# A fused scan and expert kernel: first normalisation's shift, row evictions, first-best and set-up in another order

## The chip, the cores and the metric

The kernel runs on one core of one Trainium2 chip. A core has five engines with in-order instruction streams of their own: TensorE (PE) for matrix products and transposes, VectorE (DVE), ScalarE (ACT), GpSimd (POOL) and SyncE (SP), which here only starts transfers. They meet through semaphores: an instruction waits until a counter has reached a value. The metric is the device time of one execution in microseconds (us); lower is better.

## The reference, cut to what matters

Two layers over 64 sequences of 64 tokens with 256 channels, each added to its input:

```python
x = x + wkv(w, u, k=layernorm(x), v=ctx)        # a scan over the 64 tokens of a sequence
x = x + ffn(layernorm(x), router_w, gate_w, up_w, down_w)

def step(carry, kv_t):                          # of wkv, per channel, without its rescaling
    p, q = carry
    y = (p + exp(u + k_t) * v_t) / (q + exp(u + k_t))
    p, q = exp(w) * p + exp(k_t) * v_t, exp(w) * q + exp(k_t)

logits = x @ router_w.T                         # 8 experts, the best two
expert, weight = best of logits, its share in the softmax of the best two
out = weight * (silu(x @ gate_w[expert].T) * (x @ up_w[expert].T)) @ down_w[expert].T
```

`layernorm` takes off the mean and divides by sqrt(variance + 1e-5). Each token goes to its best expert only.

## The kernel before, in words

The 4096 tokens are cut into 8 blocks of 512 (`BLOCKS`), a block being 8 whole sequences and 4 tiles of 128 tokens (`JT`). The first layer needs channels on the partitions, the second needs tokens there. So a block passes through this pipeline, each stage one step later than the one before; `step(t, s)` of every engine names in its order what it does in step s, with `back(t, n, 2)` the block of n steps ago. All has two buffers, `h` = 0 or 1.

- Stage 0, block s. SyncE has loaded its rows (`load_rows`). VectorE: `stats1` (`six`, `mv`: mean and variance of each row, L854, L858). ScalarE: `ln1`, `get_rstd1`. VectorE: `shift1`, which makes `nmr` = -mean * rstd (L865). Then `normalise`: ScalarE does tiles 0 to 2 (L543), GpSimd tile 3 (`normalise_last`, L403). TensorE: `to_channels`, eight transposes into two banks (L691), called *columns* in the prediction.
- Stage 1, block s-1. ScalarE: `exp_k` (`ek`, L489), `exp_ku` (`eb`, L494). VectorE: the scans `sk` of `ek` and `sv` of `ev` (L874, two of each). GpSimd: `weigh`, `ev` = `ek` * ctx (L371).
- Stage 2, block s-2. GpSimd: `denominator` (L393). ScalarE: `log_den`, `invert` (L502, L508), the reciprocal by logarithm. TensorE: `read_out`, two products for each half of the channels, from `ev` and `sv` (L679, L680). VectorE: `divide` (`yt`, L884). GpSimd: `residual` (`x2t`, L383).
- Stage 3, block s-3. TensorE: `logits` (L654, 16 small products) and `rows(t, 0)`, `rows(t, 1)`, which transpose two tiles each back to tokens (L669). Both halves use bank 2; ScalarE evicts each with `evacuate` (L469), and the second half of the transposes waits for the first eviction (`rows_read`).
- Stage 4, block s-4. VectorE: `keep_logits`, and `stats2`, the statistics of the second normalisation (L913, L917). ScalarE: `ln2`, `rstd2`. SyncE: `store` of the rows to a scratch in memory.

Blocks 0 to 7 are in stage 0 in steps 0 to 7, so rows are transposed and evicted in steps 3 to 10. Steps 3 to 7 have both. TensorE's order in such a step is `read_out`, `logits`, rows 0, columns, rows 1. ScalarE's is the exponentials of stages 1 and 2, `normalise`, `ln2`, eviction 0, `rstd2`, eviction 1.

Set-up work stands between the first steps: `setup_bonus` and `exp_wu` (exp of w and u), `setup_decay` (the decay row of the scans in two banks), `setup_router` (a diagonal `diag` that `read_out` needs, three casts of constants, the router's centred weights `rwc`), and `keep_router`, whose copy `rwt` TensorE waits for before step 3.

Behind the block loop `first_best` finds each token's best expert from all the logits, first for 24 of the 32 tiles and then for 8. Two products with 0/1 matrices (L714, L715) rank the tokens, and VectorE works out each token's slot: `upto` (L981), a chain of small instructions down to `lo_b` (L996), then `at_hi`, `num_hi` and `at_lo` (L999 to L1006; GpSimd makes two shares of `at_lo`, L426, as soon as `lo_b` is there). A product turns these into the list of tokens of each expert (`id_ready`). With the list GpSimd gathers rows by expert, in 39 tiles of 128, and the expert part runs over these tiles to the end.

Of the kernel before, what the change touches and what calls it, by code (L numbers as in the profile page):

```python
# [17 lines left out]
P = 128  # L18
# [4 lines left out]
BLOCKS = TOK // NB  # L23
JT = NB // P
SEQ = NB // T
NT = TOK // P
# [42 lines left out]
def build(nc, x, x_t, ctx_t, w, u, router, gate_up_t, down_t, consts, out):  # L69
# [3 lines left out]
    with ctx:  # L73
# [140 lines left out]
        x_in, xt_in, v_in, rows_out = (sems(n, 2) for n in ("x_in", "xt_in", "v_in", "rows_out"))  # L214
        six1_ready, mv1_ready, lnv1_ready, rstd1_ready, nmr1_ready, xn_ready = (sems(n, 2) for n in (
# [100 lines left out]
        def _(sp):  # L316
            def load_rows(t):
                i, h = t
                wait(sp, xn_ready[h], 2 * i)
                sp.dma_start(xr[h][:, :, :], x_v[:, 2 * i + h]).then_inc(x_in[h], 16)  # L320
# [35 lines left out]
            load_rows((0, 0))  # L356
# [6 lines left out]
        def _(pool):  # L363
# [32 lines left out]
            def normalise_last(t):  # L396

                i, h = t
                wait(pool, x_in[h], 16 * (i + 1))
                wait(pool, nmr1_ready[h], i + 1)  # L400
                wait(pool, kt_ready[h], 2 * i)
                j = JT - 1
                nc.gpsimd.tensor_scalar(xn[h][:, j, :], xr[h][:, j, :], rstd1[h][:, j:j + 1], nmr1[h][:, j:j + 1],  # L403
                                        ALU.mult, ALU.add).then_inc(xn_ready[h], 1)
# [52 lines left out]
        def _(act):  # L457
            act.dma_start(kc[:, :], consts).then_inc(const_in, 16)
            act.dma_start(wu[:, 0, :], w).then_inc(wu_in, 16)
            act.dma_start(wu[:, 1, :], u).then_inc(wu_in, 16)  # L460
            act.dma_start(rw[:, :], router).then_inc(rw_in, 16)
# [75 lines left out]
            def normalise(t):  # L537
                i, h = t
                wait(act, x_in[h], 16 * (i + 1))
                wait(act, nmr1_ready[h], i + 1)  # L540
                wait(act, kt_ready[h], 2 * i)
                for j in range(JT - 1):
                    last = nc.scalar.activation(xn[h][:, j, :], xr[h][:, j, :], ACT.Identity,  # L543
                                                bias=nmr1[h][:, j:j + 1], scale=rstd1[h][:, j:j + 1])
                last.then_inc(xn_ready[h], 1)

            def step(t, s):
# [24 lines left out]
                if active(s, 0):  # L572
                    normalise(t)
# [7 lines left out]
                if active(s, 3):  # L581
                    evacuate(before3, 1)
                if not early:
                    ln2(before4)
                    rstd2(before4)

            act.wait_ge(const_in, 16)
# [3 lines left out]
            exp_wu()  # L591
# [45 lines left out]
        def _(pe):  # L637
# [56 lines left out]
            def step(t, s):  # L694
                if active(s, 2):
                    read_out(back(t, 2, 2))
                if active(s, 3):
                    logits(back(t, 3, 2))
                    rows(back(t, 3, 2), 0)
                if active(s, 0):  # L700
                    to_channels(t)
                if active(s, 3):
                    rows(back(t, 3, 2), 1)
# [109 lines left out]
        def _(dve):  # L813
# [15 lines left out]

            def setup_router():  # L830
# [8 lines left out]
                vec.tensor_copy(order_b[:, :], kc[:, K_ORDER:K_ORDER + P])  # L839
                vec.tensor_copy(iota_b[:, :], kc[:, K_IOTA:K_IOTA + P])  # L840
                vec.tensor_copy(tile_b[:, :], kc[:, K_TILE:K_TILE + NT])
# [7 lines left out]
            def stats1(t):  # L849
                i, h = t  # L850
                wait(dve, x_in[h], 16 * (i + 1))
                wait(dve, xn_ready[h], 2 * i)
                for j in range(JT):
                    last = vec.bn_stats(six1[h][:, j, :], xr[h][:, j, :])  # L854
# [52 lines left out]
            def stats2(t):  # L907

                i, h = t
                for j in range(JT):  # L910
                    if j % 2 == 0:
                        wait(dve, rows_read[h], 2 * i + j // 2 + 1)
                    last = vec.bn_stats(six2[h][:, j, :], row[h][:, j, 0:C])  # L913
                last.then_inc(six2_ready[h], 1)
                wait_apart(dve, six2_ready[h], i + 1)
                for j in range(JT):
                    last = vec.bn_aggr(row[h][:, j, MEAN:RSTD + 1], six2[h][:, j, :])  # L917
                last.then_inc(mv2_ready[h], 1)

# [19 lines left out]
            def step(t, s):  # L939
# [5 lines left out]
                if active(s, 0):  # L945
                    shift1(t)
                if s == BLOCKS + 1:
                    for h in range(2):
                        dve.wait_ge(logit_read[h], BLOCKS // 2 - 1)
                    first_best(0, NT - 2 * JT)  # L950
                if active(s, 1):
                    scan(back(t, 1, 2), sk, ek, ek_ready, sk_ready)
                if active(s, 2):
                    divide(back(t, 2, 2))
                if active(s, 1):
                    scan(back(t, 1, 2), sv, ev, ev_ready, sv_ready)

            stats1((0, 0))
            shift1((0, 0))
            setup_bonus()  # L960
            setup_decay()
            dve.wait_ge(decay_ready, 1)
            run_blocks(step, 1, 2)
            setup_router()
            run_blocks(step, 2, 3)
# [5 lines left out]
            keep_logits(late)  # L971
            stats2(late)
            keep_logits(final)
            dve.wait_ge(logit_read[0], BLOCKS // 2)
            dve.wait_ge(logit_read[1], BLOCKS // 2)
            first_best(NT - 2 * JT, NT)
            stats2(final)
# [19 lines left out]
                                     op0=ALU.mult, op1=ALU.add).then_inc(lo_ready, 1)  # L997
            per_tile = [P, NT, TILES]
# [108 lines left out]
```

## Time and profile before

| | us |
|---|---|
| median of 3 runs | 236.6 |
| lowest and highest | 236.25, 237.54 |
| profiled execution | 236.46 |
| its span | 234.4 |
| PE busy in the span | 176.5 |
| DVE busy | 171.0 |
| POOL busy | 146.1 |
| ACT busy | 104.1 |

The span runs from the first to the last instruction of the profiled execution. The shares of busy time are means over parts of different kind. The block loop takes the first 97 us or so, the ranking follows until about 120 us, and the expert part takes the rest. On the page's chain of work that ended last, the pieces up to 75 us are nearly all VectorE's; from 124 us on they are TensorE's products and GpSimd's gathers and scatters. The change touches nothing behind the ranking.

How rows of a timeline read: start in the span, duration, engine, line, operation, what is written from what, shape, how many were merged, and in brackets how long the engine had been idle before and who released it. Two merged rows in a row can overlap a little, since the next instruction starts before the modelled end of the one before.

### The profile page before, as it was taken

The page shows a single profiled execution, that of the slowest core. Times are in us where ns is not written, and L with a number is a line of the kernel's source. Part 1 is how long each engine was busy: PE and PEld are TensorE (multiplying, and loading weights), DVE is VectorE, ACT ScalarE, POOL GpSimd, SP SyncE. Part 2 cuts the span into 40 slices and gives each one's busy share as a digit, 9 for nine tenths or more (in the row PEclk, how much of TensorE's full clock was granted, in tenths as well). Part 3 has the DMA queues.
Part 4 walks back from the last instruction along what each step waited for, and adds up shares of the span by engine and source line. Part 5 has one row for each costly group of instructions (what it writes and reads, how often), then busy time and mean ns, then how long its engine had stood idle before and what let it go on. Part 6 is the DMA issues. An engine that isn't in the chain of part 4 may idle for free.

```text
span 234.4 us, 3706 instructions
## 1 busy us (share of the span) xinstructions
PE 176.5 (75%) x824; PEld 124.3 (53%) x825; DVE 171.0 (73%) x511; ACT 104.1 (44%) x271; POOL 146.1 (62%) x144
## 2 busy tenths in 40 slices
PE   0224888697969789840308999999999999999930
PEld 0212346566665565730205777777777776776720
DVE  0589889999999999779943676766677665865630
ACT  2563877958769676233502333333323333232200
POOL 1085397695959695204446377777777777777550
PEclk9999999977967997755555999999999999999985
DMA  6469185776977356214013133333323233333200
GB/s 199 142 235 325 37 299 173 254 230 238 281 250 253 117 183 184 93 44 145 3 36 103 47 97 109 93 100 94 107 91 112 73 114 91 112 79 99 70 11 0
DMA packets 20679, 31.19 MB, mean 133 GB/s; under 512 B 2510, under 2 KB 14294, under 8 KB 20664
## 3 DMA queue, kind: packets, MB, share of 16 engines
q1 hardware_dynamic: 16472, 21.27, 27.3%
q0 software_dynamic: 3744, 9.51, 13.8%
q10 hardware_dynamic: 448, 0.23, 0.5%
q8 instruction: 6, 0.10, 0.2%
q14 instruction: 9, 0.07, 0.1%
HBM read 22.45 MB, written 9.47 MB: 136 GB/s over the span
## 4 chain that ended last, share of the span: by engine, by line
DVE 33%; PE 23%; issue 16%; POOL 12%; DMA 6%; ACT 5%; POOLq 1%; DVEq 1%; ACTq 0%
PE bank L765 11%; POOL shared L436 7%; DVE sv L874 6%; PE bank L785 6%; DVE six L854 5%; DMA shared<-x_rows,get_id 4%; DVE sk L874 4%; POOL out L442 4%; DVE yt L884 3%; DVE six L913 3%; PE bank L741 2%; DMA shared<-x 2%; DVE at_lo L1006 2%; ACT eb L508 2%; DVE nmr L865 2%
## 5 line engine op out<-in xcount | busy, mean ns | idle before, releaser
L765 PE MATMUL bank<-wgu,ngt 128*128 x156 | 54.3, 471 | 0.1
L442 POOL DMA_INDIRECT out<-ob,put_id x39 | 39.7, 1018 | 18.2 <-issue 11.7
L436 POOL DMA_INDIRECT shared<-x_rows,get_id x39 | 38.1, 977 | 17.9 <-issue 9.8
L785 PE MATMUL bank<-wdn,hht 88*128 x156 | 40.1, 380 | 0.0
L613 ACT ACTIVATE ngt<-bank 128x256 f32<-128x256 f32 x39 | 15.0, 384 | 41.5 <-PE bank L741 41.5
L1032 DVE TENSOR_SCALAR ng<-shared 128x256 f32 (+1 forms) x39 | 19.0, 488 | 19.7 <-DMA shared<-x_rows,get_id 19.1
L765 PEld LDWEIGHTS bank<-wgu,ngt 128*128 128x128 f32 x156 | 27.1, 193 | 9.6 <-issue 1.5
L691 PE MATMUL bank<-kc,shared 128*128 128x128 f32 x64 | 13.1, 371 | 22.2 <-ACT shared L543 22.2
L383 POOL TENSOR_TENSOR x2t<-yt,shared 128x512 f32<-128x512 f32 x15 | 18.8, 1272 | 16.0 <-DVE yt L884 16.0
L785 PEld LDWEIGHTS bank<-wdn,hht 88*128 88x128 f32 x156 | 26.5, 190 | 2.4 <-issue 0.2
L620 ACT ACTIVATE sg<-bank 128x176 f32<-128x176 f32 x39 | 12.4, 317 | 34.3 <-PE bank L765 34.3
L1043 DVE TENSOR_TENSOR hh<-bank,sg 128x176 f32<-128x176 f32 x39 | 13.1, 335 | 16.6 <-ACT sg L620 16.5
L691 PEld LDWEIGHTS bank<-kc,shared 128*128 128x128 f32 x64 | 10.4, 192 | 24.2 <-ACT shared L543 14.6
L371 POOL TENSOR_TENSOR ev<-shared 128x512 f32<-128x512 f32 x16 | 20.1, 1278 | 3.3 <-ACT shared L489 3.3
L679 PE MATMUL bank<-ev,diag 128*128 128x512 f32 x32 | 20.3, 718 | 2.1 <-DVE sv L874 1.1
L741 PE MATMUL bank<-kc,ng 128*128 128x128 f32 x78 | 15.8, 286 | 6.0 <-DVE ng L1032 6.0
L393 POOL TENSOR_TENSOR eb<-eb,sk 128x504 f32<-128x504 f32 x16 | 19.8, 1264 | 0.5 <-DVE sk L874 0.5
L1061 DVE SCALAR_TENSOR_TENSOR ob<-bank,wt,shared 128x256 f32<-128x256 f32 x39 | 18.4, 472 | 1.1 <-PE bank L785 0.9
L654 PEld LDWEIGHTS bank<-rwt,x2t 128*128 128x128 f32 x128 | 16.7, 205 | 3.8 <-issue 3.2
L874 DVE TENSOR_TENSOR_SCAN sk<-bank,shared 128x512 f32<-128x512 f32 x16 | 18.6, 1200 | 0.0
L874 DVE TENSOR_TENSOR_SCAN sv<-bank,ev 128x512 f32<-128x512 f32 x16 | 18.6, 1198 | 0.0
L680 PE MATMUL bank<-sv,kc 128*128 128x504 f32 x32 | 17.9, 644 | 0.0
(102 smaller groups left out, 298.0 us busy)
## 6 DMA issues: line engine op xcount, KB each, us to landing
x_rows<-row SPq DMA_DIRECT2D x8, 532.0 KB, 3.8
shared<-x SPq DMA_DIRECT2D x8, 512.0 KB, 4.0
shared<-ctx_t SPq DMA_DIRECT2D x8, 512.0 KB, 6.0
shared<-x_t SPq DMA_DIRECT2D x8, 512.0 KB, 4.0
wgu<-gate_up_t SPq DMA_DIRECT2D x8, 352.0 KB, 6.0
wdn<-down_t SPq DMA_DIRECT2D x8, 176.0 KB
shared<-x_rows,get_id POOLq DMA_INDIRECT x39, 2.8
out<-ob,put_id POOLq DMA_INDIRECT x39, 2.5
```

The costliest lines, as they stand in the source:

```text
L371: nc.gpsimd.tensor_tensor(ev[h][:, g, :], ek[h][:, g, :], vt[h][:, g, :], ALU.mult).then_inc(ev_ready[h], 1)
L383: nc.gpsimd.tensor_tensor(x2t[h][:, g, :], yt[h][:, g, :], xt[h][:, g, :], ALU.add).then_inc(x2t_ready[h], 1)
L393: nc.gpsimd.tensor_tensor(now, now, by_seq(sk[h][:, g, :])[:, :, 0:T - 1], ALU.add)\
L436: pool.indirect_dma_start(out=xg[:, n, :], out_offset=None, in_=scratch, in_offset=bass.IndirectOffsetOnAxis(ap=get_id[:, n:n + 1], axis=0 ...
L442: pool.indirect_dma_start(out=out, out_offset=bass.IndirectOffsetOnAxis(ap=put_id[:, n:n + 1], axis=0), in_=ob[n % 4][:, :], in_offset=Non ...
L679: nc.tensor.matmul(num_ps[g][:, :], diag[:, g, :], ev[h][:, g, :], start=True, stop=False)
L691: last = nc.tensor.transpose(kt_ps[g][:, j * P:(j + 1) * P], xn[h][:, j, g * P:(g + 1) * P], ident)
L741: last = nc.tensor.transpose(ngt_ps[k % 2][:, g * P:(g + 1) * P], ng[k][:, g * P:(g + 1) * P], ident)
L765: last = nc.tensor.matmul(gu_ps[k % 2][:, 0:2 * I], ngt[k][:, g, :], wgu_flat[:, g, bass.ds(at, 2 * I)], start=(g == 0), stop=(g == G - 1))
L785: last = nc.tensor.matmul(o_ps[k % 2][:, 0:C], hht[k][:, a, :], wdn_flat[:, a, bass.ds(at, C)], start=(a == 0), stop=(a == 1))
L874: vec.tensor_tensor_scan(state[h][:, g, :], decay_ps[g][:, :], data[h][:, g, :], 0.0, ALU.mult, ALU.add).then_inc(done[h], 1)
L1032: vec.tensor_scalar(ng[k][:, :], xt_[:, 0:C], xt_[:, MEAN:MEAN + 1], xt_[:, RSTD:RSTD + 1], ALU.subtract, ALU.mult).then_inc(ng_ready[k], 1)
```

## The change

- VectorE: `shift1` stands behind the `sk` scans instead of ahead of them from step 3 on.
- ScalarE: `normalise` stands behind both evictions of rows instead of ahead of `ln2` from step 3 on.
- TensorE: rows 1 stands directly behind rows 0, and columns behind both.
- VectorE at the end: `first_best` for the early tiles is taken out of step 9, covers 28 tiles instead of 24, and stands behind `add_last` and the next-to-last `keep_logits`. The late one covers 4. The statistics of the last block are split: the second half and their join stand behind `lo_b`.
- Start: the rows of block 0 are loaded in four transfers, each with a semaphore that its own `six` instruction waits for. w and u are loaded ahead of the constants. `setup_bonus` goes ahead of `stats1((0, 0))`, `exp_wu` ahead of ScalarE's wait for the constants, `setup_tables` (the three casts) stands between `stats1` and `shift1` of block 0, and `setup_router` behind `setup_decay`, ahead of step 1.

The rest of the diff follows from these (counts of `x_in` that are one lower for even blocks).

```diff
+            def load_first_rows():
+                for j in range(JT):
+                    sp.dma_start(xr[0][:, j, :], x_v[:, 0, j]).then_inc(x0_in[j], 16)
...
-            load_rows((0, 0))
+            load_first_rows()
...
-            act.dma_start(kc[:, :], consts).then_inc(const_in, 16)
             act.dma_start(wu[:, 0, :], w).then_inc(wu_in, 16)
             act.dma_start(wu[:, 1, :], u).then_inc(wu_in, 16)
+            act.dma_start(kc[:, :], consts).then_inc(const_in, 16)
...
-                if active(s, 0):
+                if active(s, 0) and s < 3:
                     normalise(t)
                 early = s < STEPS - 2
...
                 if active(s, 3):
                     evacuate(before3, 1)
+                if active(s, 0) and s >= 3:
+                    normalise(t)
...
+            exp_wu()
             act.wait_ge(const_in, 16)
             ln1((0, 0))
             get_rstd1((0, 0))
             normalise((0, 0))
-            exp_wu()
...
                     rows(back(t, 3, 2), 0)
+                    rows(back(t, 3, 2), 1)
                 if active(s, 0):
                     to_channels(t)
-                if active(s, 3):
-                    rows(back(t, 3, 2), 1)
...
+            def stats2_half(t, q):
+
+                i, h = t
+                wait(dve, rows_read[h], 2 * i + q + 1)
+                for j in (2 * q, 2 * q + 1):
                     last = vec.bn_stats(six2[h][:, j, :], row[h][:, j, 0:C])
                 last.then_inc(six2_ready[h], 1)
...
-                if active(s, 0):
+                if active(s, 0) and s < 3:
                     shift1(t)
-                if s == BLOCKS + 1:
-                    for h in range(2):
-                        dve.wait_ge(logit_read[h], BLOCKS // 2 - 1)
-                    first_best(0, NT - 2 * JT)
                 if active(s, 1):
                     scan(back(t, 1, 2), sk, ek, ek_ready, sk_ready)
+                if active(s, 0) and s >= 3:
+                    shift1(t)
...
+            setup_bonus()
             stats1((0, 0))
+            setup_tables()
             shift1((0, 0))
-            setup_bonus()
             setup_decay()
+            setup_router()
             dve.wait_ge(decay_ready, 1)
-            run_blocks(step, 1, 2)
-            setup_router()
-            run_blocks(step, 2, 3)
+            run_blocks(step, 1, 3)
...
             keep_logits(late)
+            dve.wait_ge(logit_read[0], BLOCKS // 2)
+            dve.wait_ge(logit_read[1], BLOCKS // 2 - 1)
+            first_best(0, NT - JT)
             stats2(late)
             keep_logits(final)
-            dve.wait_ge(logit_read[0], BLOCKS // 2)
             dve.wait_ge(logit_read[1], BLOCKS // 2)
-            first_best(NT - 2 * JT, NT)
-            stats2(final)
+            first_best(NT - JT, NT)
+            stats2_half(final, 0)
...
             vec.scalar_tensor_tensor(out=lo_b[:, :], in0=hi_b[:, :], scalar=-float(P), in1=slot[:, :],
                                      op0=ALU.mult, op1=ALU.add).then_inc(lo_ready, 1)
+            stats2_half(final, 1)
+            stats2_join(final)
```

The line numbers in what follows are those of each kernel's own text: L654, L669, L691, L679 and L680 of before are L661, L676, L698, L686 and L687 of after on TensorE, and ScalarE's L543, L475, L469 and L482 are L548, L480, L474 and L487.

TensorE from the logits of one step (steps 4 to 6) to the next step's, before:

```order
L654 MATMUL bank<-rwt,x2t 128x8 x8
L669 MATMUL bank<-kc,x2t 128x128 x4
L691 MATMUL bank<-kc,shared 128x128 x8
L669 MATMUL bank<-kc,x2t 128x128 x4
L679 MATMUL bank<-ev,diag 128x512
L680 MATMUL bank<-sv,kc 128x8x63
L679 MATMUL bank<-ev,diag 128x512
L680 MATMUL bank<-sv,kc 128x8x63
L654 MATMUL bank<-rwt,x2t 128x8 x8
```

and after:

```order
L661 MATMUL bank<-rwt,x2t 128x8 x8
L676 MATMUL bank<-kc,x2t 128x128 x8
L698 MATMUL bank<-kc,shared 128x128 x8
L686 MATMUL bank<-ev,diag 128x512
L687 MATMUL bank<-sv,kc 128x8x63
L686 MATMUL bank<-ev,diag 128x512
L687 MATMUL bank<-sv,kc 128x8x63
L661 MATMUL bank<-rwt,x2t 128x8 x8
```

The four transposes of rows 1 moved ahead of the eight of columns and are now listed as one row of eight with rows 0, though an eviction lies between them; columns are followed directly by the read-out.

ScalarE from the last `exp_ku` of one step to the next step's first `exp_k`, before:

```order
L494 ACTIVATE eb<-bank,bonus 128x512
L543 ACTIVATE shared<-shared,nmr,rstd 128x256 x3
L475 ACTIVATE lnv<-row,kc 128x4
L469 ACTIVATE row<-bank 128x2x256
L482 ACTIVATE row<-lnv 128x4
L469 ACTIVATE row<-bank 128x2x256
L515 ACTIVATE yt<-shared 128x16
L489 ACTIVATE shared<-bank 128x512 x2
```

and after:

```order
L499 ACTIVATE eb<-bank,bonus 128x512
L480 ACTIVATE lnv<-row,kc 128x4
L474 ACTIVATE row<-bank 128x2x256
L487 ACTIVATE row<-lnv 128x4
L474 ACTIVATE row<-bank 128x2x256
L548 ACTIVATE shared<-shared,nmr,rstd 128x256 x3
L520 ACTIVATE yt<-shared 128x16
L494 ACTIVATE shared<-bank 128x512 x2
```

The three instructions of `normalise` moved behind the second eviction of rows.

## Rows read from the trace of the kernel before

**Rows 1.** The page's first line.

```profile
span 234.4 us, 3706 instructions
```

**Rows 2.** Timeline of VectorE, step 6 and the start of step 7.

```profile
60.34 1.38 DVE L854 BATCH_NORM_STATS2 six<-shared 128x6 f32<-128x256 f32 x4
...
64.28 0.90 DVE L865 SCALAR_TENSOR_TENSOR nmr<-mv,rstd 128x4 f32<-128x4 f32 x1
65.10 2.32 DVE L874 TENSOR_TENSOR_SCAN sk<-bank,shared 128x512 f32<-128x512 f32 x2
...
70.76 1.37 DVE L854 BATCH_NORM_STATS2 six<-shared 128x6 f32<-128x256 f32 x4
```

**Rows 3.** Timeline of GpSimd, the same step.

```profile
62.66 2.50 POOL L371 TENSOR_TENSOR ev<-shared 128x512 f32<-128x512 f32 x2
```

**Rows 4.** Timeline of TensorE, steps 3 to 9: rows are L669, columns L691.

```profile
35.74 0.63 PE L669 MATMUL bank<-kc,x2t 128*128 128x128 f32 x4
37.19 1.09 PE L691 MATMUL bank<-kc,shared 128*128 128x128 f32 x8 [0.82 <-ACT shared L543]
...
43.74 0.63 PE L669 MATMUL bank<-kc,x2t 128*128 128x128 f32 x4
46.28 1.97 PE L691 MATMUL bank<-kc,shared 128*128 128x128 f32 x8 [1.91 <-ACT shared L543]
...
54.33 0.64 PE L669 MATMUL bank<-kc,x2t 128*128 128x128 f32 x4
56.70 1.97 PE L691 MATMUL bank<-kc,shared 128*128 128x128 f32 x8 [1.74 <-ACT shared L543]
...
64.66 0.63 PE L669 MATMUL bank<-kc,x2t 128*128 128x128 f32 x4
67.11 1.97 PE L691 MATMUL bank<-kc,shared 128*128 128x128 f32 x8 [1.82 <-ACT shared L543]
...
76.68 0.64 PE L669 MATMUL bank<-kc,x2t 128*128 128x128 f32 x4
77.53 1.09 PE L691 MATMUL bank<-kc,shared 128*128 128x128 f32 x8 [0.21 <-ACT shared L543]
...
86.88 1.11 PE L669 MATMUL bank<-kc,x2t 128*128 128x128 f32 x4 [0.85 <-ACT row L469]
...
95.70 0.66 PE L669 MATMUL bank<-kc,x2t 128*128 128x128 f32 x4 [0.75 <-ACT row L469]
```

**Rows 5.** Timeline of ScalarE: `normalise` of step 6, evictions of step 9.

```profile
65.49 1.57 ACT L543 ACTIVATE shared<-shared,nmr,rstd 128x256 f32<-128x256 f32 x3
...
95.05 0.60 ACT L469 ACTIVATE row<-bank 128x512 f32<-128x512 f32 x1 [1.94 <-PE bank L669]
...
96.46 0.60 ACT L469 ACTIVATE row<-bank 128x512 f32<-128x512 f32 x1 [0.71 <-PE bank L669]
```

**Rows 6.** Timeline of VectorE, steps 1 to 3.

```profile
18.75 0.38 DVE L833 TENSOR_REDUCE rsum<-rw 8x1 f32<-8x256 f32 x1
...
21.66 1.39 DVE L854 BATCH_NORM_STATS2 six<-shared 128x6 f32<-128x256 f32 x4
...
30.33 0.14 DVE L847 COPY rwt<-bank 128x16 f32<-128x16 f32 x1
```

**Rows 7.** Busy time by stretch; the third number from the end is the granted clock.

```profile
56.00:56.50 0.50, 0.00 (x0) 0.00 (x0) 0.50 (x1) 0.50 (x2) 0.00 (x0) 0.66 0.73 183
```

**Rows 8.** Timeline of TensorE, the second of the two rank products.

```profile
102.67 0.42 PE L715 MATMUL bank<-hot,one_b 128*128 128x256 bf16 x1
```

**Rows 9.** Timeline of VectorE, the end of the last statistics and the slots.

```profile
103.39 0.75 DVE L913 BATCH_NORM_STATS2 six<-row 128x6 f32<-128x256 f32 x2 [0.93 <-ACT row L469]
...
104.55 0.65 DVE L981 TENSOR_TENSOR_SCAN upto<-same_e,bank 128x256 f32<-128x256 f32 x1
...
108.58 1.45 DVE L999 TENSOR_TENSOR at_hi<-iota_b,hi_b 128x1248 bf16<-128x1248 bf16 x1
110.07 2.61 DVE L1002 TENSOR_TENSOR num_hi<-at_hi,tile_b 128x1248 bf16<-128x1248 bf16 x1
```

More of the change, by code:

```diff
@@ L214, in build @@
         x_in, xt_in, v_in, rows_out = (sems(n, 2) for n in ("x_in", "xt_in", "v_in", "rows_out"))
+        x0_in = sems("x0_in", JT)
         six1_ready, mv1_ready, lnv1_ready, rstd1_ready, nmr1_ready, xn_ready = (sems(n, 2) for n in (
@@ L398, in normalise_last @@
                 i, h = t
-                wait(pool, x_in[h], 16 * (i + 1))
+                wait(pool, x_in[h], 16 * (i + h))
                 wait(pool, nmr1_ready[h], i + 1)
@@ L538, in normalise @@
                 i, h = t
-                wait(act, x_in[h], 16 * (i + 1))
+                wait(act, x_in[h], 16 * (i + h))
                 wait(act, nmr1_ready[h], i + 1)
@@ L828, in setup_decay, with setup_tables @@
                 last.then_inc(decay_ready, 1)
+            def setup_tables():
+                dve.wait_ge(const_in, 16)
+                vec.tensor_copy(order_b[:, :], kc[:, K_ORDER:K_ORDER + P])
+                vec.tensor_copy(iota_b[:, :], kc[:, K_IOTA:K_IOTA + P])
+                vec.tensor_copy(tile_b[:, :], kc[:, K_TILE:K_TILE + NT])
             def setup_router():
@@ L838, in setup_router @@
                 vec.tensor_scalar_mul(rmean[:, :], rsum[:, :], 1.0 / C).then_inc(setup_v, 1)
-                vec.tensor_copy(order_b[:, :], kc[:, K_ORDER:K_ORDER + P])
-                vec.tensor_copy(iota_b[:, :], kc[:, K_IOTA:K_IOTA + P])
-                vec.tensor_copy(tile_b[:, :], kc[:, K_TILE:K_TILE + NT])
                 dve.wait_ge(setup_v, 4)
@@ L850, in stats1 @@
                 i, h = t
-                wait(dve, x_in[h], 16 * (i + 1))
+                wait(dve, x_in[h], 16 * (i + h))
                 wait(dve, xn_ready[h], 2 * i)
                 for j in range(JT):
+                    if t == (0, 0):
+                        wait(dve, x0_in[j], 16)
                     last = vec.bn_stats(six1[h][:, j, :], xr[h][:, j, :])
@@ L905, in keep_logits, with stats2_join @@
                 last.then_inc(logit_read[h], 1)
-            def stats2(t):
+            def stats2_half(t, q):
                 i, h = t
-                for j in range(JT):
-                    if j % 2 == 0:
-                        wait(dve, rows_read[h], 2 * i + j // 2 + 1)
+                wait(dve, rows_read[h], 2 * i + q + 1)
+                for j in (2 * q, 2 * q + 1):
                     last = vec.bn_stats(six2[h][:, j, :], row[h][:, j, 0:C])
                 last.then_inc(six2_ready[h], 1)
-                wait_apart(dve, six2_ready[h], i + 1)
+            def stats2_join(t):
+                i, h = t
+                wait_apart(dve, six2_ready[h], 2 * i + 2)
                 for j in range(JT):
@@ L918, in stats2 @@
                 last.then_inc(mv2_ready[h], 1)
+            def stats2(t):
+                stats2_half(t, 0)
+                stats2_half(t, 1)
+                stats2_join(t)
             done = [0]
```

## The prediction, made before the kernel after was run

> **What bounds the kernel now.** I read the page's head first: the profiled execution has a span of 234.4 us [rows 1] in a time of 236.46, so 2.1 lie around the span; the median of the runs is 236.6, 0.1 away, and I make the sum against 236.46. The chain of waits then says which engine sets the first 105 us: VectorE, nearly without a break. Its timeline shows one step of the block loop from 60.34 to 70.76, 10.42 us, with no idle time in it [rows 2]. The step holds one odd piece: the shift of the first normalisation, `nmr`, 4 columns, takes 0.90, and the scans behind it start 0.82 after it. On GpSimd's timeline the two `ev` products run from 62.66 to 65.16 [rows 3], and `nmr` ends at 65.18: it waits for GpSimd's instruction to end. The change aims at this.
>
> TensorE is not the bound now: before it transposes a block to channels ("columns" below) it idles 1.7 to 1.9 us, from 64.66 + 0.63 to 67.11 for instance [rows 4]. What it waits for there is ScalarE's `normalise`, which ends at 65.49 + 1.57 = 67.06 [rows 5], 0.05 before.
>
> **Start.** Rows in quarters let three of the four `six` instructions run before the last quarter lands: at most 3/4 of 1.38 = 1.0 [rows 2]. Against it the constants now leave ScalarE's queue behind w and u, and VectorE waits for both; if they come last this gain is nothing or below. I take 0.7, nearer to the upper end because the constants are under half of the rows' bytes. `setup_router` leaves the path: from 18.75 to 21.66, 2.91 us [rows 6]. It now stands where VectorE waited for ScalarE's `exp_w`. The three copies of `setup_tables` lie under ScalarE's ln and exp. So step 2 ends 3.6 earlier, and `rwt`, behind which TensorE begins step 3, moves from 30.33 [rows 6] to 26.7.
>
> **Steps 3 to 7, VectorE.** The shift behind the `sk` scans comes 2.2 us later, when GpSimd is between `weigh` and `residual`; I count 0.08 for it in place of 0.82. The step would be 10.42 - 0.75 = 9.67.
>
> **Steps 3 to 7, TensorE and ScalarE.** Here is the cost. Before, TensorE did rows 0, columns, rows 1, and ScalarE normalised first and evicted the rows after that. Now both put the two row halves ahead. `rows(t, 1)` must wait for the first eviction, since both halves share one bank; the second eviction waits for it; `normalise` stands behind that eviction on ScalarE; columns wait for `normalise`; and the read-out of the next step is queued behind columns on TensorE. So everything on TensorE in a step is one chain, closed from step to step, with two stretches of ScalarE in it that nothing on TensorE covers. Its length, at the high clock:
> - columns, rows 1, read-out and logits back to back: from 37.19 to 43.74, 6.55 [rows 4] (rows 1 moves, its length stays);
> - rows 0, 0.63, and the eviction with both hand-overs, which is the gap ahead of rows 1 at 95.70: 0.75 [rows 4];
> - the second eviction and `normalise`: 0.10 from 95.70 + 0.66 to 96.46, then 0.60, 1.57 and 0.05 [rows 4, 5]: 2.32.
>
> The sum is 10.25. Even so it is above VectorE's 9.67 and takes back most of what the shift gives (10.42 before).
>
> Then the clock. In the three steps before in which columns came after 1.7 to 1.9 us of idleness, the eight transposes took 1.97 us, against 1.09 where they came after 0.8 or less [rows 4]. In the middle one the granted clock is seen to fall inside the gap, from the 2.4 GHz level toward 1.2 (0.66 as the mean of 56.00 to 56.50) [rows 7]. From columns to rows 0 of the next step then took 46.28 to 54.33, 56.70 to 64.66 and 67.11 to 76.68: 8.05, 7.96 and 9.57, against 6.55 at the high clock [rows 4]. The losses are 1.50, 1.41 and 3.02, mean 1.98. Before, these losses were free, because TensorE had slack. Now the gap ahead of columns is 2.32, with another of 0.75 shortly before it, and the loss stands on the closed chain. Step: 10.25 + 1.98 = 12.2, against 10.42.
>
> The Trainium skill (TensorE: Matmul & The Clock Gate, section "HAM oscillation — how this bites in real kernels") puts the danger only at gaps longer than one it names, and 2.3 us is shorter than that. By it the clock would stay up, which is rival A. The trace does not agree: three gaps of 1.7 to 1.9 us were followed by transposes at the low level's duration [rows 4].
>
> Where does the chain begin? With `rwt` at 26.7, rows 0 of step 3 comes as before 35.74 - 30.33 = 5.41 later [rows 4, 6], at 32.1; then 0.63 + 0.75 + 0.66 + 2.32 = 4.36 to columns: 36.5. Before, columns of step 3 stood at 37.19 [rows 4]. So of the 3.6 us won at the start 0.7 are left already. Four closed steps on, columns of step 7 come at 36.5 + 4 x 10.25 + 4 x 1.98 = 85.4. Before: 77.53 [rows 4]. **Plus 7.9 us.** The start is hidden in it: a gain there only shortens the 36.5. By the smallest loss four times it is 36.5 + 41.0 + 5.6 = 83.1, plus 5.6; by the largest 89.6, plus 12.1.
>
> **End of the block loop, from columns of step 7.** TensorE's order in steps 8 to 10 is unchanged, and it is the late engine: after columns and the stretch to rows 0 of 8.05, then 0.63 + 0.75, rows 1 of step 8 comes 9.4 after columns, as before (86.88 - 77.53 = 9.35 [rows 4]), and the rank products end as far behind columns as before: 102.67 + 0.42 - 77.53 = 25.56 [rows 4, 8]. `first_best` over 28 tiles in place of 24 now stands behind `add_last`, where VectorE waited for TensorE; it is hidden, and would show if TensorE came earlier than that. The scan `upto` started at 104.55, 1.46 after the rank products, because VectorE first finished the statistics of the last block. Now half of these wait behind `lo_b`: the scan gains about 1.4. What is moved, from 103.39 to 104.55, 1.16 [rows 9], comes back ahead of `at_hi`. GpSimd meanwhile has its `at_lo` products running, and `num_hi` took 2.61 beside them against about 1.4 for `at_hi`, of the same size, before them [rows 9]; now `at_hi` falls beside them too: 0.3, between 0 and 1.2. The last rows' store begins later by the same 1.2, beside `num_hi` and `at_lo`, which are longer than it. Sum of this part: -1.4 + 1.16 + 0.3 = 0.
>
> The expert part behind it is the same instructions and moves as a whole. **Sum: 236.46 + 7.9 = 244.4.**
>
> **Rivals.**
> A. *The clock stays up* in steps 4 to 8. Then columns of step 7 stand at 36.5 + 41.0 = 77.5, as before, and the end loses its cold pieces, about two of the smallest loss, 3: 233.5, faster. For it: row transposes now break the idleness in two. Against it: rows 7, with a shorter gap.
> B. *The clock falls only in every other step*: 36.5 + 41.0 + 2 x 1.41 = 80.3, plus 2.8: 239.3. For it: after a wait of ScalarE the clock can hold, as at 95.70, where rows 1 took 0.66 after a gap of 0.75.
> C. *VectorE stays the bound*, because my chain is shorter than the 9.67 of VectorE (evictions overlapping more than I read): five steps less 0.75 and all of the start, 236.46 - 3.7 - 3.6 = 229.2. It decides as soon as the chain is under 9.67; the order of the instructions speaks against it.
> D. *The clock stays up in the loop alone*, and the end is as cold as before: columns of step 7 at 77.5, the end at nothing, 236.5.
>
> **How the numbers follow.** The forecast (clock down in each step, 242 to 248.6) gets 0.70, B 0.13, A 0.08, C 0.03, D 0.04, above 248.6 0.02. The range takes in the forecast's own bounds and the better half of B: 239.0 to 248.6. A difference under 0.5%, 1.2 us, is no difference that a measurement of this kernel can tell. Faster by more than that: A and C, 0.11. Within it: D, 0.05. Slower: 0.84.
>
> **What would show it.** In the profile after: start-to-start of columns between steps 4 and 7 at 11.7 to 13.3 rather than 10.4; VectorE no longer full in these steps, its waits ended by TensorE's read-out or ScalarE's `ek`; `nmr` short (0.16) in steps 3 to 7; ScalarE's rows evictions waiting for TensorE twice a step; the granted clock at its low level ahead of each columns transpose and into the read-out. `rwt` near 26.7; columns of step 3 near 36.5; `upto` at once behind the rank products. I am wrong if columns come every 10.3 us or less (clock, rival A), or if VectorE shows no idle time between steps (rival C).

## The result and the profile after

The kernel after takes 242.3 us (median of 4 runs, 241.1 to 243.13), the kernel before beside it 237.03 (236.25 to 237.54). The ratio is 1.0221, with a 95% interval of 1.0166 to 1.0276: slower by 2.2%. The forecast was 244.4, in a range of 239.0 to 248.6.

The head of the page of the kernel after answers to [rows 1]. TensorE is busy 181.1 us instead of 176.5, with the same instructions, and VectorE 167.0 instead of 171.0. The chain that ended last has changed sides: TensorE's share of it is 49%, where it was 23% and VectorE's 33%; the last line of the fence is that of the kernel before.

```profile
span 240.4 us, 3706 instructions
...
PE 181.1 (75%) x824; PEld 125.8 (52%) x825; DVE 167.0 (69%) x511; ACT 104.6 (44%) x271; POOL 145.3 (60%) x144
...
PE 49%; issue 12%; DVE 12%; POOL 10%; ACT 7%; DMA 6%; POOLq 1%; SPq 1%; DVEq 0%; ACTq 0%
...
DVE 33%; PE 23%; issue 16%; POOL 12%; DMA 6%; ACT 5%; POOLq 1%; DVEq 1%; ACTq 0%
```

TensorE's timeline of the kernel after, steps 3 to 9, answers to [rows 4]. L676 is the transposes of rows, L698 columns, L687 the last product of a read-out half, L661 the logits.

```profile
32.70 0.64 PE L676 MATMUL bank<-kc,x2t 128*128 128x128 f32 x4
34.02 0.66 PE L676 MATMUL bank<-kc,x2t 128*128 128x128 f32 x4 [0.69 <-ACT row L474]
36.83 1.97 PE L698 MATMUL bank<-kc,shared 128*128 128x128 f32 x8 [2.15 <-ACT shared L548]
...
48.44 1.97 PE L698 MATMUL bank<-kc,shared 128*128 128x128 f32 x8 [2.15 <-ACT shared L548]
...
56.93 0.63 PE L676 MATMUL bank<-kc,x2t 128*128 128x128 f32 x4
58.31 0.66 PE L676 MATMUL bank<-kc,x2t 128*128 128x128 f32 x4 [0.75 <-ACT row L474]
61.18 1.97 PE L698 MATMUL bank<-kc,shared 128*128 128x128 f32 x8 [2.22 <-ACT shared L548]
...
74.38 1.97 PE L698 MATMUL bank<-kc,shared 128*128 128x128 f32 x8 [2.21 <-ACT shared L548]
...
86.10 1.97 PE L698 MATMUL bank<-kc,shared 128*128 128x128 f32 x8 [2.22 <-ACT shared L548]
...
96.41 1.02 PE L686 MATMUL bank<-ev,diag 128*128 128x512 f32 x2
...
99.82 1.85 PE L661 MATMUL bank<-rwt,x2t 128*128 128x8 f32 x16
...
103.39 2.27 PE L661 MATMUL bank<-rwt,x2t 128*128 128x8 f32 x16
```

Columns come at 36.83, 48.44, 61.18, 74.38 and 86.10, so the steps are 11.61, 12.74, 13.20 and 11.72 us long; before, VectorE's step of 10.4 set them. In front of each stand the two gaps that the prediction named: 0.7 us while ScalarE evicts rows 0, 2.2 us while it evicts rows 1 and then normalises. And each time the eight transposes take 1.97 us, the duration of the low clock.

The busy time by stretch of the kernel after (the third number from the end is the granted clock) shows the clock falling inside the second gap and coming back about seven microseconds later, in the read-out of the next step:

```profile
60.00:60.50 0.50, 0.00 (x0) 0.00 (x0) 0.50 (x8) 0.50 (x2) 0.00 (x0) 0.77 1.02 358
60.50:61.00 0.50, 0.00 (x0) 0.00 (x0) 0.50 (x3) 0.50 (x2) 0.00 (x0) 0.50 0.68 230
67.00:67.50 0.50, 0.50 (x2) 0.19 (x1) 0.31 (x1) 0.50 (x2) 0.01 (x1) 0.91 1.07 356
67.50:68.00 0.50, 0.50 (x3) 0.19 (x2) 0.00 (x0) 0.40 (x2) 0.50 (x1) 1.00 0.74 270
```

VectorE's timeline of the kernel after, the same step, answers to [rows 2]. It has idle time now, and in this step all of it is ended by ScalarE's `ek`, which follows columns, or by TensorE's read-out (L687); in two of the other steps ScalarE's `eb` ends a part:

```profile
58.27 1.38 DVE L865 BATCH_NORM_STATS2 six<-shared 128x6 f32<-128x256 f32 x4
...
63.11 2.34 DVE L885 TENSOR_TENSOR_SCAN sk<-bank,shared 128x512 f32<-128x512 f32 x2 [0.82 <-ACT shared L494]
65.38 0.32 DVE L876 SCALAR_TENSOR_TENSOR nmr<-mv,rstd 128x4 f32<-128x4 f32 x1
66.63 0.68 DVE L895 TENSOR_TENSOR yt<-bank,eb 128x504 f32<-128x504 f32 x1 [0.93 <-PE bank L687]
68.62 0.68 DVE L895 TENSOR_TENSOR yt<-bank,eb 128x504 f32<-128x504 f32 x1 [1.31 <-PE bank L687]
69.22 2.33 DVE L885 TENSOR_TENSOR_SCAN sv<-bank,ev 128x512 f32<-128x512 f32 x2
71.46 1.38 DVE L865 BATCH_NORM_STATS2 six<-shared 128x6 f32<-128x256 f32 x4
```

Where the difference between the two profiled executions, 236.46 and 242.31, lies:

| stretch | before | after | difference |
|---|---|---|---|
| to columns of step 7 | 77.53 | 86.10 | +8.57 |
| from there to `get_id`, the list of tokens (start) | 40.94 | 37.03 | -3.91 |
| from there to the end of the span | 115.93 | 117.27 | +1.34 |
| outside the span | 2.06 | 1.91 | -0.15 |
| sum | 236.46 | 242.31 | +5.85 |

(`get_id` starts at 118.47 before and at 123.13 after.)

### The profile page after: what moved, and what is told of

It reads as the page before. It is cut to its first block, busy times and chain, and to the rows that moved or that the text cites. A ratio compares the mean times of both kernels' runs of the same rounds, so it can differ in the third digit from the quotient of the medians.

```text
span 240.4 us, 3706 instructions
## 1 busy us (share of the span) xinstructions
PE 181.1 (75%) x824; PEld 125.8 (52%) x825; DVE 167.0 (69%) x511; ACT 104.6 (44%) x271; POOL 145.3 (60%) x144
## 4 chain that ended last, share of the span: by engine, by line
PE 49%; issue 12%; DVE 12%; POOL 10%; ACT 7%; DMA 6%; POOLq 1%; SPq 1%; DVEq 0%; ACTq 0%
PE bank L771 11%; PE bank L686 7%; POOL shared L441 7%; PE bank L687 6%; PE bank L661 6%; PE bank L791 5%; PE bank L698 5%; PE bank L676 4%; DMA shared<-x_rows,get_id 4%; ACT shared L548 4%; POOL out L447 3%; ACT row L474 2%; PE bank L747 2%; DVE sv L885 2%; DMA shared<-x 2%
## 5 line engine op out<-in xcount | busy, mean ns | idle before, releaser
L771 PE MATMUL bank<-wgu,ngt 128*128 x156 | 55.4, 480 | 0.1
L791 PE MATMUL bank<-wdn,hht 88*128 x156 | 40.1, 380 | 0.0
L698 PE MATMUL bank<-kc,shared 128*128 128x128 f32 x64 | 14.8, 408 | 25.8 <-ACT shared L548 25.8
L771 PEld LDWEIGHTS bank<-wgu,ngt 128*128 128x128 f32 x156 | 27.6, 197 | 10.0 <-issue 2.1
L1052 DVE TENSOR_SCALAR ng<-shared 128x256 f32 (+1 forms) x39 | 18.4, 472 | 19.8 <-DMA shared<-x_rows,get_id 19.2
L698 PEld LDWEIGHTS bank<-kc,shared 128*128 128x128 f32 x64 | 11.8, 213 | 27.9 <-ACT shared L548 18.9
L686 PE MATMUL bank<-ev,diag 128*128 128x512 f32 x32 | 22.7, 800 | 1.0 <-DVE rwt L856 1.0
L474 ACT ACTIVATE row<-bank 128x512 f32<-128x512 f32 x16 | 9.6, 599 | 24.0 <-PE bank L676 24.0
L687 PE MATMUL bank<-sv,kc 128*128 128x504 f32 x32 | 19.5, 696 | 0.0
```

Of the source, the lines that this page charges most:

```text
L686: nc.tensor.matmul(num_ps[g][:, :], diag[:, g, :], ev[h][:, g, :], start=True, stop=False)
L687: nc.tensor.matmul(by_seq(num_ps[g][:, :])[:, :, 1:T], ident, by_seq(sv[h][:, g, :])[:, :, 0:T - 1], start=False, stop=True).then_inc(num_ ...
L698: last = nc.tensor.transpose(kt_ps[g][:, j * P:(j + 1) * P], xn[h][:, j, g * P:(g + 1) * P], ident)
L771: last = nc.tensor.matmul(gu_ps[k % 2][:, 0:2 * I], ngt[k][:, g, :], wgu_flat[:, g, bass.ds(at, 2 * I)], start=(g == 0), stop=(g == G - 1))
L791: last = nc.tensor.matmul(o_ps[k % 2][:, 0:C], hht[k][:, a, :], wdn_flat[:, a, bass.ds(at, C)], start=(a == 0), stop=(a == 1))
```

## The experiments

Eleven kernels were run, four, four and three at a time, each group on one chip beside the kernel before, whose median there was 237.73, 237.83 and 236.68. Times are medians; ratios are against the kernel before.

### Which part costs

Two of the three moves in steps 3 to 7 close the chain: `normalise` behind the evictions on ScalarE and rows 1 ahead of columns on TensorE. I call them the closing moves. The third is the late shift.

*mid_undone* is the kernel after with the three moves in steps 3 to 7 taken back:

```diff
-                if active(s, 0) and s < 3:
+                if active(s, 0):
                     normalise(t)
...
-                if active(s, 0) and s >= 3:
-                    normalise(t)
...
                     rows(back(t, 3, 2), 0)
-                    rows(back(t, 3, 2), 1)
                 if active(s, 0):
                     to_channels(t)
+                if active(s, 3):
+                    rows(back(t, 3, 2), 1)
...
-                if active(s, 0) and s < 3:
+                if active(s, 0):
                     shift1(t)
...
-                if active(s, 0) and s >= 3:
-                    shift1(t)
```

> The kernel after, with the order of steps 3 to 7 of before (shift ahead of the sk scans, normalise ahead of the evictions, columns between rows 0 and rows 1); start and end as after. Theory (closed chain of TensorE and ScalarE): the loss is all in these three moves, so VectorE bounds the loop again with 10.4 us a step and the start's gain (rwt 25.58 instead of 30.33, 4.75 us) is carried to the end, with 1 to 2 us from the end: 230 to 232 us. Rival (start or end make the kernel slow, by transfers in quarters or the later statistics): no better than 240.

Measured: 230.16 us, ratio 0.9682 (0.9621 to 0.9743). Columns of steps 4 to 7 come at 41.26, 51.68, 62.08 and 72.49, 10.4 apart. Start and end are not the cause; together they are worth 3% and the three moves took more than that away.

*mid_alone* is the kernel before with those three moves alone (the diff above, reversed).

> The kernel before with the three moves of steps 3 to 7 alone. Theory: columns of step 3 at 30.33 + 5.41 + 4.36 = 40.1, then four steps of 12.3, so columns of step 7 near 89.4 against 77.53; the end gives 1.5 to 3 back: 244 to 247 us. Rival (start or end are the cause): 237.

Measured: 247.74 us, ratio 1.0433 (1.0373 to 1.0492), a little above the upper end that was expected. Columns of step 7 come at 91.43 (89.4 expected, from a first one at 41.64 where I had 40.1; 1.30 of this stands at `rwt` already, 31.63 for 30.33).

*rows_order_alone* makes the same moves but leaves the shift ahead of the `sk` scans:

```diff
-                if active(s, 0):
+                if active(s, 0) and s < 3:
                     normalise(t)
...
                     evacuate(before3, 1)
+                if active(s, 0) and s >= 3:
+                    normalise(t)
...
                     rows(back(t, 3, 2), 0)
+                    rows(back(t, 3, 2), 1)
                 if active(s, 0):
                     to_channels(t)
-                if active(s, 3):
-                    rows(back(t, 3, 2), 1)
```

> The kernel before with normalise behind both evictions and rows 1 ahead of columns in steps 3 to 7; the shift stays ahead of the sk scans. Theory (closed chain): the place of the shift does not matter, as slow as with all three moves, 244 to 247 us, columns 11.6 to 13.2 us apart. Rival (the late shift delays normalise): about 237.

Measured: 248.18 us, ratio 1.0474 (1.0411 to 1.0537). As slow as with the late shift, and again a little above what was expected. Its timeline of TensorE has the same pattern:

```profile
48.42 0.63 PE L671 MATMUL bank<-kc,x2t 128*128 128x128 f32 x4
49.74 0.66 PE L671 MATMUL bank<-kc,x2t 128*128 128x128 f32 x4 [0.69 <-ACT row L469]
52.55 1.97 PE L693 MATMUL bank<-kc,shared 128*128 128x128 f32 x8 [2.15 <-ACT shared L543]
```

*shift_alone* is the opposite cut: only the shift moves, the orders of ScalarE and TensorE stay.

```diff
-                if active(s, 0):
+                if active(s, 0) and s < 3:
                     shift1(t)
...
                     scan(back(t, 1, 2), sk, ek, ek_ready, sk_ready)
+                if active(s, 0) and s >= 3:
+                    shift1(t)
```

> The kernel before with the shift behind the sk scans from step 3 on; orders of ScalarE and TensorE stay. Theory (closed chain): no closed chain, so no big loss; VectorE's step could fall from 10.42 to 9.67, but ScalarE, whose normalise stands ahead of the evictions, now waits for the shift (nmr comes 2.2 us later than its last exponential): 235 to 239 us. Rival (the late shift is what costs): 243 or more.

Measured: 234.64 us, ratio 0.9859 (0.9783 to 0.9934): faster by 0.7 to 2.2%, and just below the 235 that was the lower end. Its VectorE timeline shows why. `nmr` takes 0.14 us, where [rows 2] has 0.90, and ScalarE had no use for it any earlier: its `normalise` starts at 56.50, 1.07 after the end of `nmr`.

```profile
53.07 2.30 DVE L874 TENSOR_TENSOR_SCAN sk<-bank,shared 128x512 f32<-128x512 f32 x2
55.29 0.14 DVE L865 SCALAR_TENSOR_TENSOR nmr<-mv,rstd 128x4 f32<-128x4 f32 x1
```

So the loss is in the order of rows, evictions, `normalise` and columns, that is in the two closing moves. They were run only together. `normalise` behind both evictions can't be had by itself: it would wait for the transposes of rows 1, and these stand behind columns, which wait for it. Rows 1 ahead of columns, with `normalise` still in front, could be run and was not, so how much that move costs alone is open.

### The clock or the order: filling the gaps

The closing moves lengthen the chain in two ways, by order (10.25 us at the high clock) and by the clock (about 2 more). *after_filled* separates them. It is the kernel after with transposes of a constant in the two gaps, into the part of bank 0 that columns overwrite next; nobody reads them.

```diff
+            def fill(t, n):
+                pi, ph = back(t, 1, 2)
+                wait(pe, eb_ready[ph], 2 * pi + 1)
+                for _ in range(n):
+                    nc.tensor.transpose(kt_ps[0][:, 0:P], kc[:, K_ID:K_ID + P], ident)
...
                     rows(back(t, 3, 2), 0)
+                    if active(s, 0):
+                        fill(t, 4)
                     rows(back(t, 3, 2), 1)
                 if active(s, 0):
+                    if s >= 3:
+                        fill(t, 15)
                     to_channels(t)
```

> The kernel after, with transposes of a constant that nobody reads put on TensorE in the two gaps of steps 3 to 7: 4 between rows 0 and rows 1, 15 between rows 1 and columns (0.116 us each at the high clock). Theory (clock is 1.98 us of each step): the clock stays at 2.4 GHz, columns come every 10.3 to 10.5 us instead of 12.3, the kernel is 8 us faster than after: 233 to 236 us. Rival (the chain is long for another reason and the slow clock only accompanies it): no gain, 242, or slower by the work added.

Measured: 229.34 us, ratio 0.9675 (0.9619 to 0.9731), 13 us under the kernel after, more than expected. TensorE's timeline, the step from columns at 45.50 to those at 55.80; L695 is the filling:

```profile
45.50 1.09 PE L704 MATMUL bank<-kc,shared 128*128 128x128 f32 x8 [0.52 <-ACT shared L548]
...
51.54 0.64 PE L676 MATMUL bank<-kc,x2t 128*128 128x128 f32 x4
52.02 0.60 PE L695 MATMUL bank<-kc 128*128 128x128 f32 x4
52.93 0.66 PE L676 MATMUL bank<-kc,x2t 128*128 128x128 f32 x4 [0.31 <-ACT row L474]
53.42 1.80 PE L695 MATMUL bank<-kc 128*128 128x128 f32 x15
55.80 1.09 PE L704 MATMUL bank<-kc,shared 128*128 128x128 f32 x8 [0.58 <-ACT shared L548]
```

Columns take 1.09 us, and they come at 35.32, 45.50, 55.80, 66.10 and 76.39: steps of 10.18, 10.30, 10.30 and 10.29. The prediction had worked out 10.25 for this chain at the high clock. The filling isn't in the way: TensorE still idles 0.31 ahead of rows 1 and 0.58 ahead of columns, both ended by ScalarE. So the length of the chain and the price of the clock are both shown, each by itself. Of the 13.7 us between the two spans (240.4 and 226.7), 9.71 lie ahead of columns of step 7 (86.10 against 76.39), 2.46 from there to `get_id` (37.03 against 110.96 - 76.39 = 34.57), and 1.53 in the expert part (117.27 against 226.7 - 110.96 = 115.74). I had expected the first alone, 8 us.

Does a high clock help by itself? *mid_undone_filled* puts 12 such transposes ahead of columns in *mid_undone*, where VectorE bounds the loop.

```diff
                 if active(s, 0):
+                    if s >= 3:
+                        fill(t, 12)
                     to_channels(t)
```

> mid_undone (start and end of after, loop of before) with 12 transposes of a constant on TensorE ahead of columns in steps 3 to 7. Theory: VectorE bounds this loop, so a high clock gives nothing in steps 4 to 7 (columns stay 10.4 us apart) and at most 1 to 2 us behind them: 228 to 231 us. Rival (a high clock is worth as much here as in the kernel after, 13 us): below 222.

Measured: 230.94 us, ratio 0.9755 (0.971 to 0.98), no faster than 230.16 (ratio 0.9682) without them. Columns of steps 5 to 7 take 1.09 and still come 10.4 apart (52.09, 62.52, 72.92). Between these two loops, the clock is worth something only in the one in which TensorE is on the closed chain.

### The other parts by themselves, and together

*start_alone* is the kernel before with the new start: `load_first_rows`, w and u first, the set-up moved.

> The kernel before with the start of after alone (rows of block 0 in quarters, w and u ahead of the constants, set-up moved). Theory: rwt at 25.6 instead of 30.33 and VectorE bound behind it, so all of it is carried: 237 - 4.7 = 232.3 us. Rival (the loop takes it back, as something else bounds it): 235 to 237.

Measured: 231.92 us, ratio 0.9768 (0.9723 to 0.9814). `rwt` starts at 25.61 instead of 30.33, 4.7 us earlier, and the gain is carried to the end.

*end_alone* is the kernel before with the new order of `first_best` and of the last statistics.

> The kernel before with the end of after alone (first_best for 28 tiles behind add_last, the last statistics split). Theory: first_best no longer stands ahead of divide (2.15 us earlier add_last), upto directly behind the rank products (1.4), 1.16 back ahead of at_hi: 1 to 3 us faster, 234 to 236 us. Rival (the split only moves the work on the chain): 236.5 to 238.

Measured: 234.84 us, ratio 0.9886 (0.9837 to 0.9936).

*shift_start_end* puts the three together: the kernel after without its two closing moves (rows 1 behind columns again, `normalise` ahead of the evictions).

> The kernel after without its two closing moves: columns between rows 0 and rows 1, normalise ahead of the evictions; the late shift, the start and the end stay. Closed chain as the only harm: the three gains add, -4.7 (start), -2.5 (end) and -2 to -3 (shift), 226 to 229 us. Rival (the late shift needs the evictions first, else normalise stalls): 230 or more, no better than without it.

Measured: 227.05 us, ratio 0.9599 (0.9559 to 0.9639). The product of the three ratios alone (0.9768, 0.9886, 0.9859) is 0.952: 4.0 of 4.8% arrive.

### A version that beats both

VectorE loses time on the shift because it waits for GpSimd's instruction. *nmr_gpsimd* lets GpSimd make it, in *mid_undone*, and VectorE no longer does:

```diff
+            def shift_here(t):
+                i, h = t
+                wait(pool, rstd1_ready[h], i + 1)
+                nc.gpsimd.tensor_tensor(mr1[h][:, :], mv1[h][:, :, 0], rstd1[h][:, :], ALU.mult).then_inc(mr1_ready[h], 1)
+                wait(pool, mr1_ready[h], i if h else i - 1)
+                nc.gpsimd.tensor_scalar(nmr1[h][:, :], mr1[h][:, :], -1.0, 0.0, ALU.mult, ALU.add).then_inc(nmr1_ready[h], 1)
...
                 if active(s, 0):
+                    if s >= 3:
+                        shift_here(t)
                     normalise_last(t)
...
-                if active(s, 0):
+                if active(s, 0) and s < 3:
                     shift1(t)
```

> mid_undone with the shift of steps 3 to 7 made on GpSimd, behind its weigh products, in two small instructions (product, then times -1), so that VectorE neither does it nor waits for GpSimd's instruction to end. Theory: VectorE's step falls from 10.42 to 9.6 and TensorE or ScalarE takes over at about 10: 1 to 4 us faster than mid_undone, 228 to 231. Rival (ScalarE's own order is already a closed chain near 10.4): equal to mid_undone.

Measured: 226.08 us, ratio 0.954 (0.9488 to 0.9593), 4.1 under *mid_undone* by the medians and 3.4 by the ratios (0.9682 less 0.954, of 237.8); better than the 228 that was the lower end. GpSimd's timeline: the two small instructions take 0.2 us each, behind `ev`, and `normalise_last` starts 0.16 after the second ends.

```profile
54.91 2.51 POOL L378 TENSOR_TENSOR ev<-shared 128x512 f32<-128x512 f32 x2
57.38 0.20 POOL L406 TENSOR_TENSOR mr<-mv,rstd 128x4 f32<-128x4 f32 x1
57.68 0.20 POOL L408 TENSOR_SCALAR nmr<-mr 128x4 f32<-128x4 f32 x1
58.04 0.56 POOL L417 TENSOR_SCALAR shared<-shared,rstd,nmr 128x256 f32<-128x256 f32 x1 [0.16 <-issue]
```

VectorE is full again, with a step of 9.57 us, from 52.60 to 62.17:

```profile
52.60 1.38 DVE L875 BATCH_NORM_STATS2 six<-shared 128x6 f32<-128x256 f32 x4
...
62.17 1.38 DVE L875 BATCH_NORM_STATS2 six<-shared 128x6 f32<-128x256 f32 x4
```

*nmr_gpsimd_filled* adds the 12 transposes ahead of columns to it.

> The shift on GpSimd and the 12 transposes ahead of columns together. VectorE's step is 9.6 us. If TensorE's cold stretches bounded any step of the kernel without them, this gains 0 to 2 us on it: 224 to 227 us. Rival (the added transposes get in the way of columns): slower than 226.1.

Measured: 226.27 us, ratio 0.9545 (0.9514 to 0.9577), the same. The best time found is thus 226.1 us, 4.6% under the kernel before, with the start and end of the kernel after, without its closing moves. It isn't shown to beat *shift_start_end*, which needs no new instruction: the intervals of the two ratios (0.9488 to 0.9593 and 0.9559 to 0.9639) overlap.

## Why the prediction was right, point by point

**The closed chain: right.** 10.25 us at the high clock, measured 10.18 to 10.30 in *after_filled*. The cause is the order of the two closing moves: *rows_order_alone* has the loss, *shift_alone* has not.

**The clock: right.** The losses over 10.25 were 1.36, 2.49, 2.95 and 1.47, mean 2.07; forecast 1.98, with bounds of 1.41 and 3.02 from three steps of the kernel before; the smallest lay just below. They were not uniform in either kernel: in the kernel after the granted clock rose again about 3, 5, 6 and 3 us behind the start of columns of steps 3 to 6, and the small losses are those of the early returns. The eight transposes took 1.97 us behind all five gaps of 2.2 us. The rule of the Trainium skill (TensorE: Matmul & The Clock Gate, section "HAM oscillation — how this bites in real kernels"), which warns of longer gaps, did not hold for these. Rival A, in which the clock stays up, put columns of step 7 at 77.5; in the kernel with the gaps filled they came at 76.39.

**The start: right in kind, too small, and made good by luck.** `rwt` came at 25.58 instead of 30.33 [rows 6], 4.75 us, not 3.6. The quarters gave 0.58 where I had 0.7 (`nmr` of block 0 at 7.41, before at 7.99), and the old place of `setup_router` its 2.91 [rows 6]. What I had wrong is the new place. I let the set-up fill VectorE's wait for `exp_w`, at no cost and no gain. But `exp_wu` had moved too: `exp_w` ran at 4.07 instead of 9.74, and the wait was gone. VectorE's copies of the decay row began 0.10 behind the start of `nmr` and not 2.17, 2.07 us won, of which the set-up took 1.02 back. The last 0.20 is a shorter `nmr` in step 1. The sum is 4.74.

VectorE's timelines, before (L835, L826) and after:

```profile
10.16 0.67 DVE L826 COPY bank<-exp_w 128x504 f32<-128x504 f32 x1 [1.73 <-issue]
...
19.06 2.00 DVE L835 TENSOR_SCALAR diag<-kc,exp_u 128x128 f32<-128x128 f32 x2
...
7.51 0.68 DVE L832 COPY bank<-exp_w 128x504 f32<-128x504 f32 x1
...
8.69 0.40 DVE L845 TENSOR_REDUCE rsum<-rw 8x1 f32<-8x256 f32 x1
9.02 0.46 DVE L847 TENSOR_SCALAR diag<-kc,exp_u 128x128 f32<-128x128 f32 x2
...
9.84 1.39 DVE L865 BATCH_NORM_STATS2 six<-shared 128x6 f32<-128x256 f32 x4
...
12.37 0.16 DVE L876 SCALAR_TENSOR_TENSOR nmr<-mv,rstd 128x4 f32<-128x4 f32 x1 [0.66 <-ACT rstd L540]
```

`setup_router` took 2.91 us in its old place and takes 1.15 here, from 8.69 to 9.84, though its three casts moved out as well (together 0.35). The diagonals took 2.0 us beside GpSimd's `ev` products and take 0.46 while GpSimd is idle.

Columns of step 3 came at 36.83, forecast 36.5, against 37.19 before. That the two agree is luck: `rwt` was 1.1 earlier than forecast, and rows 0 came 7.12 behind it and not 5.41, since the read-out of step 3 met a low clock too (from 25.79 to 31.00, 5.21 us; before, 30.53 to 34.04, 3.51). The prediction had no term for that.

**Columns of step 7: right.** 86.10, forecast 85.4, before 77.53.

**The end: the step that failed.** I put the stretch from columns of step 7 to the list at no change; it was 3.91 us shorter. The prediction took TensorE to be as cold there as before ("the rank products end as far behind columns as before", 25.56), and let VectorE's new order at the end change nothing ahead of them. The rank products ended 22.8 behind columns (108.49 + 0.42 - 86.10). The clock had come back in the read-out of step 8 and held through step 9. The read-out of step 9 took 3.41 us from 96.41 to 99.82, where before it had been 4.64 from 87.98 to 92.62:

```profile
87.98 2.07 PE L679 MATMUL bank<-ev,diag 128*128 128x512 f32 x2
...
92.62 1.85 PE L654 MATMUL bank<-rwt,x2t 128*128 128x8 f32 x16
```

The last logits began 17.3 behind columns instead of 19.2; 0.50 of this is VectorE's, which no longer does `first_best` ahead of the `keep_logits` that they wait for. In them the clock fell, as before, but later: from their start to the rows 0 behind them it was 2.13 us (103.39 to 105.52) instead of 3.02 (96.69 to 99.71). *mid_alone* and *end_alone* part the two causes. The rank products ended 24.1 behind columns of step 7 in *mid_alone*, with the closing moves and the end of before (115.14 + 0.42 - 91.43), and 24.0 in *end_alone*, the other way round (100.95 + 0.42 - 77.37). So each change by itself takes about 1.5 of the 25.56, and both together 2.75. What decides when the clock comes back is open.

The scan `upto` did move up to the rank products (1.4 as forecast), and `first_best` was hidden. The moved statistics cost 1.15 ahead of `at_hi`, and `at_hi` itself 0.35 more, both as forecast (1.16 + 0.3). But with them in between, more of GpSimd's `at_lo` products (113.19 to 117.08) lay behind VectorE when it came to the next instructions: `num_hi` took 2.40 instead of 2.61 and its three `at_lo` together 3.08 instead of 4.14. I had counted what the products would cost `at_hi` and not what the others would be spared. Timeline of VectorE after, answering to [rows 9]:

```profile
108.94 0.69 DVE L999 TENSOR_TENSOR_SCAN upto<-same_e,bank 128x256 f32<-128x256 f32 x1 [0.21 <-PE bank L721]
...
114.17 1.80 DVE L1019 TENSOR_TENSOR at_hi<-iota_b,hi_b 128x1248 bf16<-128x1248 bf16 x1
116.00 2.40 DVE L1022 TENSOR_TENSOR num_hi<-at_hi,tile_b 128x1248 bf16<-128x1248 bf16 x1
...
123.13 0.18 DVE L1032 TENSOR_SCALAR get_id<-put_id 128x39 int32<-128x39 int32 x1
```

From `upto` to `get_id` it is 14.19 us against 13.92, so 0.27 instead of 1.46.

**The expert part: 1.34 longer, not forecast.** Its instructions are the same. The granted clock in its first stretch (124 to 130 and 130 to 136) was 0.68 and 1.00 before and is 0.50 and 0.55 after. The list arrives 4.7 us later, so the same absolute stretch is not the same work. But the second group of four products with the expert's weights took 1.35 us before and 2.56 after, which is 1.21 of the 1.34:

```profile
127.89 1.35 PE L765 MATMUL bank<-wgu,ngt 128*128 x4
...
132.66 2.56 PE L771 MATMUL bank<-wgu,ngt 128*128 x4
```

From `get_id` to the end the kernels measured here spread over 115.7 (*after_filled*) to 117.4 (*mid_undone*, 229.0 - 111.59), somewhat more than one such late return of the clock. I have not steered this clock by itself, and what decides it stays open.

**The shift: smaller than said, without effect.** `nmr` took 0.75 us in step 3 and 0.31 or 0.32 in steps 4 to 7, not 0.16: GpSimd's `ev` products, which wait for `ek` behind the late columns, still ran there. VectorE had idle time anyway.

Between the profiled executions the forecast was +7.9 and the measured difference is +5.85: 0.7 more at columns of step 7, 3.9 less at the end, 1.3 more in the expert part, 0.15 less outside the span. The failing term is the end. That the total is only 2 us off owes something to luck, since the unforecast 1.3 of the expert part stands against it.

## What to carry to other kernels

Before an instruction is moved behind another, ask whether the moved order closes a loop over two engines from one step to the next; if it does, add the loop up once around, hand-overs included, and compare it with the busy time of the engine that bounds the loop now. A slow clock of TensorE cost nothing while TensorE had slack (230.16 us with it, 230.94 without) and all of itself once TensorE was on such a loop (242.3 and 229.3), so the same gaps that were free before must be priced again. And work that is moved is to be costed again at its new place, by its new neighbours and by whether the wait that it was to fill is still there: the diagonals took 2.0 us beside GpSimd and 0.46 without it, and the wait for `exp_w` had gone.

## What was not expected of the hardware

A four-column instruction of VectorE with two inputs, `nmr`, took 0.14 to 0.16 us by itself and up to 0.9 while GpSimd had a product under way, ending with that product's end; the two instructions in its place on GpSimd took 0.2 each, and VectorE's step went from 10.4 to 9.57 us. Transposes that nobody reads, 19 in a step, made the kernel after 13 us faster; 12 in a step did nothing where VectorE bounds the loop. The tiny loads of w and u landed 5.2 and 6.2 us after their issue when they stood behind the constants in their queue, and 2.4 after it when they stood ahead (the rows of block 0, on the other queue, came in four transfers by then).
